# Trainium2, layer 0 of a two-layer block: output projection joined to its norm by chunks, and the experts joined to the adding of their rows

## The chip, the cores and the metric

The kernel runs on the 8 cores of one Trainium2 chip. Cores 0 to 3 work on one image, cores 4 to 7 on the other. The metric is the device time of the slowest core in microseconds. Each core computes layer 0 for its whole image and layer 1 for a quarter of it, and nothing is exchanged between cores, so a microsecond saved in layer 0 is saved on every core.

## The reference, cut to what matters

Layer 0 is a softmax attention with a 3x3 depthwise convolution on its values, an output projection with bias and residual, and then a mixture of 8 experts of which each token uses 2:

```python
out = out + lepe
out = einsum('oc,bchw->bohw', w_proj, out) + b_proj      # output projection
x   = x + out                                            # residual
t   = to_tokens(x)
xn  = layernorm(layernorm(t))                            # outer norm, then the one inside the expert layer
w, idx = top_k(softmax(layernorm(t) @ Wr + br), 2), normalised
y_e = gelu((xn*ln_g[e] + ln_b[e]) @ W1[e] + b1[e]) @ W2[e] + b2[e]
t   = t + sum over the two chosen e of w[e] * y_e
```

An image has N = 2304 tokens of C = 256 channels. Channels lie on the 128 partitions in CT = 2 halves. Layer 1 follows (another attention, then 8 dense experts) and isn't touched.

## The kernel before, in words

The program is a row of stages. Each stage is one block: five instruction streams (TensorE, VectorE, ScalarE, GpSimd and SyncE), each with its own hand-written order, tied by semaphores. A stage ends with a barrier of all five, which the profile shows as a release by L114 (the block's own line), and its buffers in SBUF and PSUM are given back.

The 2304 tokens are worked on in NCH = 6 chunks of CH = 384, and each chunk is SUB = 3 tiles of 128 tokens (TT = 18 tiles in all). Around the change the stages are these:

1. `softmax_attention` leaves its result in `out_cm`. Its last work is a row of GpSimd additions at L1018.
2. `project_out` (L1420). For each chunk and each half `m` of the output channels TensorE makes two fp32 matmuls of 384 columns into one of four PSUM banks (L1449), and VectorE adds bias and residual into `x_cm` (L1466).
3. `layer_norm` (L159). GpSimd clears `b1_rows` (L344), then adds the two channel halves of each chunk (`both`, L346). TensorE makes the mean by a matmul with ones (L214). VectorE centres (L253), ScalarE squares (L326), VectorE adds the squares of both halves (L262), TensorE makes three small matmuls for the variance (L224), ScalarE takes roots (L313, L314), VectorE inverts (L266), TensorE spreads the result over the partitions (L235), VectorE normalises (L272), ScalarE rounds to fp16 (L332), and GpSimd makes the fp16 remainder of the first four chunks (L354), VectorE that of the last two (L278). The order of TensorE runs two chunks of means ahead. GpSimd has all six `both` first and the remainders behind them. SyncE starts the loads of small tables and, behind the clear, of the 8 MB of expert weights `raw` that the next stage wants.
4. `sort_tokens` (L1572). Router logits (L1505 first), choice of the two experts, ranks, tables, and the first indirect DMAs.
5. `sorted_experts` (L1841). The chosen rows are worked on in TILES = 26 tiles, 17 of them of 256 slots and 9 of 128. GpSimd issues indirect DMAs: gathers of rows (L1832), gathers of weights (L1874), and scatters of results into `y_tokens` in DRAM (L1881). TensorE turns the rows (L1909), makes hidden products (L154 to L156) and output products (L1934 to L1936), ScalarE the gelu (L1957) and its fp16 part (L1963), VectorE the remainder (L1991) and the copy out of PSUM (L1980). GpSimd's last act is to wait for both `y_stored` semaphores, which count the scatters.
6. `add_tokens` (L2172). GpSimd clears `weights` and `b2_rows` (L2204, L2206), VectorE copies the router weights in (L2256), TensorE turns them (L2216, 18 fp32 transposes) and ScalarE copies them out (L2237). SyncE waits for both clears, loads `b2_rows` and then fetches the two result rows of each tile of tokens (`picked`, L2200, 18 loads of 256 KB through a ring of 6). VectorE weighs the first row (L2244) and adds the second weighed (L2246) into `acc`, TensorE makes the b2 products (L2227, one of 384 columns for each half) and turns `acc` back to channels (L2229, three of 128 columns for each half), and VectorE adds to `x_cm` (L2252).
7. `layer_norm` of layer 1.

TensorE's order in `add_tokens` waits for the whole chunk's `combined` before the b2 products of that chunk.

Of the kernel before, what the change touches and what calls it, by code (L numbers as in the profile page):

```python
# [158 lines left out]
def layer_norm(core, src, hi, lo, norm_const, eps_tile, span=WHOLE, whole=None, add_back=False, again=None, fetch=(), weights=(), begun=(), clear=None):  # L159
# [11 lines left out]
    RING = 3  # L171
    with ExitStack() as ctx:
# [7 lines left out]
        var_ps = core.ps(ctx, "var_ps", [P, 2, 512])  # L180
# [3 lines left out]
                 "sqrt_loaded", "cleared")  # L184
        (both_ready, mean_ready, centred_ready, square_ready, squares_ready, var_ready, std_ready, first_ready,
         rstd_ready, spreaded, norm_ready, hi_ready, lo_ready, back_ready, ratio_ready, fetched, w_high, w_low,
         sqrt_loaded, cleared) = (core.sem(n) for n in names)
# [3 lines left out]
        tiles = [slice(c * SUB, (c + 1) * SUB) for c in range(NCH)]  # L191
        lo_on_pool = [not add_back and c not in (NCH - 2, NCH - 1) for c in range(NCH)]
# [15 lines left out]
        def _(pe):  # L208
# [7 lines left out]
            def variance(c):  # L216
                pe.wait_ge(squares_ready, c + 1)
                if c >= 2:

                    pe.wait_ge(std_ready, c - 1)  # L220
                    if again:
                        pe.wait_ge(first_ready, c - 1)
                for t in range(SUB):
                    mm = pe.matmul(var_ps[0:TP, c % 2, t:t + 1], both_squares[:, c % 2, t * TP:(t + 1) * TP], mean_ones[:, 0:1],  # L224
                                   start=True, stop=True)
# [24 lines left out]
        def _(dve):  # L250
# [34 lines left out]

            for step in range(NCH + 3):
                if step < NCH:
                    centre(step)
# [18 lines left out]
        def _(act):  # L307
            def deviation(c):
                act.wait_ge(var_ready, c + 1)
                variances = var_ps[0:TP, c % 2, 0:SUB]  # L310
# [30 lines left out]
        def _(pool):  # L341

            if clear is not None:
                pool.memset(clear[:], 0.0).then_inc(cleared, 1)  # L344
            for c in range(NCH):
                pool.tensor_tensor(both[:, c], src[:, 0, chunk[c]], src[:, 1, chunk[c]], ALU.add).then_inc(both_ready, 1)  # L346
            for c in range(NCH):
# [4 lines left out]
                elif lo_on_pool[c]:  # L352
                    pool.wait_ge(hi_ready, c + 1)
                    pool.tensor_tensor(lo[:, :, chunk[c]], centred[:, :, chunk[c]], hi[:, :, chunk[c]],  # L354
                                       ALU.subtract).then_inc(lo_ready, 1)
# [1485 lines left out]
def sorted_experts(core, x_rows, w, w_in, w_dram, w_row, tile_bias, ident16, y_tokens, source_row, target_row, rows, rows_in):  # L1841
# [704 lines left out]
```

## Time and profile before

| | us |
|---|---|
| median of 3 runs | 1469.1 |
| lowest and highest of them | 1454.09, 1491.14 |
| the profiled execution | 1456.94 |
| its span, slowest core (core 5) | 1455.1 |
| spans of its 8 cores | 1426.3 to 1455.1 |
| granted TensorE clock, mean of each core | 0.913 to 0.925 |

The busy shares of the slowest core over the whole span are TensorE 86%, VectorE 61%, ScalarE 56% and GpSimd 54%. These are averages over stages with different limits. The change touches two places, at 681 to 731 us and at 1038 to 1083 us of the span, and has to be read there.

### The profile page before, as it was taken

How to read it: one execution, taken by the hardware profiler on the slowest of the kernel's cores; microseconds unless marked ns; L12 is line 12 of the kernel's file. 1: busy time of each engine (PE TensorE's matmuls, PEld its weight loads, DVE VectorE, ACT ScalarE, POOL GpSimd, SP SyncE). 2: the span in 40 equal slices, each digit the busy share in tenths (PEclk: the TensorE clock that was granted, in tenths of full speed). 3: DMA queues.
4: the chain of work that ended last, by engine and by line, in shares of the span. 5: the costliest groups of instructions: out<-in, count | busy, mean ns of one | idle time of the engine just before them, and what ended most of it. 6: DMA issues, size and time to landing. Idle time of an engine off the chain costs nothing. (4 is left out here: it accounts for less than half of the span.)

```text
span 1455.1 us, 48755 instructions; the slowest of 8 cores (1426.3 to 1455.1 us)
## 1 busy us (share of the span) xinstructions
PE 1244.5 (86%) x21443; PEld 953.4 (66%) x21443; DVE 882.8 (61%) x1597; ACT 816.4 (56%) x1338; POOL 791.7 (54%) x559
## 2 busy tenths in 40 slices
PE   5868999999999999996887999999578479798697
PEld 4542577867876776774545887888556268586566
DVE  3437888778877887751573444444266646465468
ACT  3322688788777888883344665556226535353134
POOL 3023479889777888884314434343213499930164
PEclk8886999999999999998777999999888789999779
DMA  4256122332223322220465776877053732720030
GB/s 119 88 154 136 37 74 70 108 95 71 74 70 108 96 74 70 70 94 6 153 265 187 257 262 220 271 226 260 23 176 96 202 88 61 152 56 24 1 102 31
DMA packets 86932, 171.93 MB, mean 118 GB/s; under 512 B 12296, under 2 KB 69400, under 8 KB 81088
## 3 DMA queue, kind: packets, MB, share of 16 engines
q1 hardware_dynamic: 78848, 103.01, 24.6%
q0 software_dynamic: 7872, 65.81, 13.6%
q8 instruction: 168, 2.75, 0.8%
q14 instruction: 44, 0.36, 0.1%
HBM read 130.66 MB, written 38.01 MB: 116 GB/s over the span
## 5 line engine op out<-in xcount | busy, mean ns | idle before, releaser
L976 DVE TENSOR_REDUCE part_max<-m_ps 128x1 f32<-128x512 f32 (+1 forms) x720 | 417.3, 631 | 114.9 <-PE m_ps L803 112.8
L949 ACT ACTIVATE prob<-s_ps 128x1024 f32<-128x1024 f32 x324 | 330.8, 1026 | 97.6 <-PE s_ps L822 96.7
L1058 POOL TENSOR_TENSOR prob<-prob 128x1024 f32<-128x1024 f32 x108 | 256.7, 2384 | 117.4 <-ACT prob L949 96.9
L803 PE MATMUL m_ps<-ks,qs 96*32 96x512 f16 (+1 forms) x2880 | 272.4, 373 | 14.0 <-DMA ks<-qk_scratch 11.3
L822 PE MATMUL s_ps<-qs,ks 128*32 128x256 f16 x5184 | 224.8, 275 | 15.0 <-ACT prob L949 9.0
L834 PE MATMUL acc_ps<-prob,vs 128*32 128x256 f32 x2592 | 222.3, 382 | 0.6 <-ACT taken_sb L887 0.3
L822 PEld LDWEIGHTS s_ps<-qs,ks 128*32 128x32 f16 x5184 | 169.4, 97 | 63.6 <-ACT prob L949 12.9
L1957 ACT ACTIVATE h<-h_ps,tile_bias 128x256 f32<-128x256 f32 (+1 forms) x208 | 88.6, 426 | 100.1 <-PE h_ps L156 68.2
L1991 DVE TENSOR_TENSOR hl<-h,hh 128x256 f16<-128x256 f32 (+1 forms) x208 | 78.8, 379 | 107.9 <-ACT hh L1963 98.1
L803 PEld LDWEIGHTS m_ps<-ks,qs 96*32 96x32 f16 x2880 | 105.2, 97 | 54.8 <-DVE part_max L976 25.8
L834 PEld LDWEIGHTS acc_ps<-prob,vs 128*32 128x32 f32 x2592 | 100.8, 110 | 46.5 <-ACT taken_sb L887 6.4
L1322 ACT ACTIVATE kept<-s_ps 128x768 f32<-128x768 f32 x90 | 73.0, 812 | 93.6 <-PE s_ps L1251 93.6
L1355 DVE TENSOR_SCALAR kept<-s_ps 128x768 f32<-128x768 f32 x90 | 86.0, 957 | 60.5 <-PE s_ps L1251 60.5
L1251 PE MATMUL s_ps<-qs,ks 124*32 124x192 f16 x2880 | 105.4, 250 | 14.7 <-DMA ks<-in_penalties 7.5
L154 PE MATMUL h_ps<-x,w 128*128 128x256 f16 (+1 forms) x416 | 101.9, 258 | 15.0 <-ACT h L1957 14.1
L1266 PE MATMUL acc_ps<-kept,vs 128*32 128x192 f32 x1440 | 102.1, 330 | 5.4 <-issue 4.8
L156 PE MATMUL h_ps<-x,w 128*128 128x256 f16 (+1 forms) x416 | 101.6, 257 | 0.0
L155 PE MATMUL h_ps<-x,w 128*128 128x256 f16 (+1 forms) x416 | 101.5, 257 | 0.0
L1251 PEld LDWEIGHTS s_ps<-qs,ks 124*32 124x32 f16 x2880 | 84.8, 97 | 24.6 <-issue 15.8
L1936 PE MATMUL y_ps<-w,hl 128*128 128x256 f16 x344 | 95.0, 276 | 1.3 <-issue 1.1
L1934 PE MATMUL y_ps<-w,hh 128*128 128x256 f16 x344 | 95.2, 277 | 1.1 <-issue 1.1
L1935 PE MATMUL y_ps<-w,hh 128*128 128x256 f16 x344 | 95.1, 276 | 0.0
(314 smaller groups left out, 2532.3 us busy)
## 6 DMA issues: line engine op xcount, KB each, us to landing
raw<-in_L_ffn_W SPq DMA_DIRECT2D x24, 1024.0 KB, 9.2
w_scratch<-parts SPq DMA_DIRECT2D x16, 1024.0 KB, 5.1
ks<-in_penalties SPq DMA_DIRECT2D x12, 504.0 KB
ks<-qk_scratch SPq DMA_DIRECT2D x9, 576.0 KB, 9.2
v_scratch<-v_tok SPq DMA_DIRECT2D x12, 384.0 KB, 3.0
picked<-y_tokens SPq DMA_DIRECT2D x18, 256.0 KB, 4.2
w_in<-in_L_ffn_w SPq DMA_DIRECT2D x16, 256.0 KB, 3.1
qs<-qk_scratch SPq DMA_DIRECT2D x54, 64.0 KB, 6.6
```

The lines of the kernel that those rows point to most:

```text
L154: pe.matmul(out, w_hi, x_hi, start=first, stop=False)
L155: pe.matmul(out, w_hi, x_lo, start=False, stop=False)
L156: return pe.matmul(out, w_lo, x_hi, start=False, stop=last)
L803: mm = pe.matmul(m_ps[quarter * HD:(quarter + 1) * HD, n % BANKS, 0:size], qs[unit % Q_RING][0:3 * HD, h, first:first + HD], ks[unit // Q_ ...
L822: mm = pe.matmul(s_ps[i % 2][quarter * HD:(quarter + 1) * HD, h], ks[unit // Q_UNITS][:, h, first:first + HD], qs[unit % Q_RING][:, h], st ...
L834: mm = pe.matmul(acc_ps[h * HD:(h + 1) * HD, 0:QB], vs[unit // Q_UNITS][:, kt, h * HD:(h + 1) * HD], prob[:, i % PROBS, h], start=kt == 0, ...
L949: act.activation(prob[:, i % PROBS], s_ps[i % 2][:], ACT.Exp, scale=SCALE).then_inc(weighed, 1)
L976: dve.tensor_reduce(part_max[:, b, h * Q_TILES + tile, run:run + 1], m_ps[:, n % BANKS, 0:KEY_RUNS[run][1]], AX.X, ALU.max).then_inc(item_ ...
L1058: pool.tensor_tensor(prob2[:, pair % 2], prob[:, i % PROBS], prob[:, (i + 1) % PROBS], ALU.add).then_inc(paired, 1)
L1251: mm = pe.matmul(out.rearrange("p (b t) -> p b t", b=OWN_ROWS // BAND), ks[p % 2][:, h, key:key + CELL], queries_of(qs[g][:, h], block), s ...
L1266: mm = pe.matmul(acc_ps[h * HD:(h + 1) * HD, p % 2, 0:QUERIES], vs[g][:, row * CELLS + col, h * HD:(h + 1) * HD], kept[:, n % KEPT, h], st ...
L1934: pe.matmul(out, hh[:, b, m, tok], w2(j % W_RING, 0, m), start=m == 0, stop=False)
```

## The change

Four edits, all in layer 0.

**The projection goes into the norm (`front`).** `project_out` is no longer called for layer 0. `layer_norm` gets the projection's weights, bias and input and makes the projection chunk by chunk on TensorE (`project_chunk`) and VectorE (`add`), in its own order. For the PSUM banks that `y_ps` takes, the rings of `mean_ps` and `rstd_ps` go from 3 to 2 and `var_ps` from 2 to 1. GpSimd waits for the chunk's `added` before each `both`, and does the remainder of chunk c - 4 behind `both` of chunk c, for c from 4. The clear, the small tables and the loads of `raw` are now in the stage that starts with the projection.

**The adding of rows goes into the experts' stage.** `add_tokens` is gone. Its clears stand in GpSimd's order behind the first gathers, its copies of `comb` in VectorE's order at tile 1, its load of `b2_rows` at the start on SyncE. The wait for `y_stored` moves from GpSimd to SyncE, which fetches `picked` right behind it. The turning of the weights comes behind the last output products on TensorE.

**Weighing moves.** The first row is weighed by ScalarE (Copy with a scale) in place of VectorE.

**Order on TensorE.** The b2 products of a chunk stand ahead of the wait for its `combined`.

Buffers: `out_cm` is allocated first, and the two weight buffers `w` of the sort stage come to lie where it was, so that the norm can still read it.

```diff
 def layer_norm(...)
-    RING = 3
+    RING = 2 if front else 3
+        y_ps = core.ps(ctx, "y_ps", [P, CT, 512]) if front else None
...
             def variance(c):
                 pe.wait_ge(squares_ready, c + 1)
-                if c >= 2:
-                    pe.wait_ge(std_ready, c - 1)
+                kept = 1 if front else 2
+                if c >= kept:
+                    pe.wait_ge(std_ready, c - kept + 1)
...
+            def project_chunk(c):
+                weight, _, o_cm = front
+                for m in range(CT):
+                    if c:
+                        pe.wait_ge(added, CT * (c - 1) + m + 1)
+                    for k in range(CT):
+                        mm = pe.matmul(y_ps[:, m, 0:CH], weight[:, k, m * P:(m + 1) * P], o_cm[:, k, chunk[c]], start=k == 0, stop=k == CT - 1)
+                    mm.then_inc(projected, 1)
+            if front:
+                project_chunk(0)
             for c in range(min(2, NCH)):
+                if front:
+                    project_chunk(c + 1)
                 mean(c)
             for c in range(NCH):
+                if front and c + 3 < NCH:
+                    project_chunk(c + 3)
                 if c + 2 < NCH:
                     mean(c + 2)
                 variance(c)
...
+            def add(c):
+                _, bias, _ = front
+                for m in range(CT):
+                    dve.wait_ge(projected, CT * c + m + 1)
+                    x = src[:, m, chunk[c]]
+                    dve.scalar_tensor_tensor(out=x, in0=y_ps[:, m, 0:CH], scalar=bias[:, m:m + 1], in1=x, op0=ALU.add, op1=ALU.add).then_inc(added, 1)
+            if front:
+                add(0)
             for step in range(NCH + 3):
+                if front and step + 1 < NCH:
+                    add(step + 1)
                 if step < NCH:
                     centre(step)
...
             for c in range(NCH):
+                if front:
+                    pool.wait_ge(added, CT * (c + 1))
                 pool.tensor_tensor(both[:, c], ...).then_inc(both_ready, 1)
+                if front and c >= 4:
+                    lower(c - 4)
 def sorted_experts(...)
+        @block.sync
+        def _(sp):
+            sp.wait_ge(cleared, 2)
+            sp.dma_start(b2_rows[0:E, :], b2).then_inc(b2_in, 16)
+            for b in range(2):
+                sp.wait_ge(y_stored[b], ...)
+            for t in range(TT):
+                if t >= PICKED:
+                    sp.wait_ge(combined, t - PICKED + 1)
+                sp.dma_start(picked[:, t % PICKED], ...).then_inc(fetched[t % PICKED], 16)
...
+            pool.memset(weights[:], 0.0).then_inc(cleared, 1)
+            pool.memset(b2_rows[:], 0.0).then_inc(cleared, 1)
             for j in range(TILES):
...
                 scatter(j)
-            for b in range(2):
-                pool.wait_ge(y_stored[b], ...)
...
             output_products(TILES - 1)
+            (transposes of `weights` into x_ps, as in add_tokens)
+            pe.wait_ge(b2_in, 16)
+            for c in range(NCH):
+                pe.wait_ge(w_ready, c + 1)
+                if c >= 2:
+                    pe.wait_ge(added, c - 1)
+                for k in range(CT):
+                    pe.matmul(h_ps[:, c % 2 * CT + k, 0:CH], b2_rows[:, k * P:(k + 1) * P], turned_weights[:, c], start=True, stop=False)
+                pe.wait_ge(combined, SUB * (c + 1))
+                for k in range(CT):
+                    for t in range(SUB):
+                        mm = pe.matmul(h_ps[:, c % 2 * CT + k, t * P:(t + 1) * P], acc[:, c * SUB + t, k * P:(k + 1) * P], ident[:], start=False, stop=t == SUB - 1)
+                mm.then_inc(summed, 1)
...
+            for t in range(TT):
+                act.wait_ge(fetched[t % PICKED], 16 * (t // PICKED + 1))
+                act.activation(acc[:, t], picked[:, t % PICKED, 0], ACT.Copy, scale=slot_weight[:, 0, t:t + 1]).then_inc(weighed, 1)
```

## Rows read from the trace of the kernel before

**Rows 1.** The page: the granted TensorE clock in 40 slices of the span

```profile
PEclk8886999999999999998777999999888789999779
```

**Rows 2.** Stretches: busy us (instructions) of each engine, granted clock, DMA share, GB/s

```profile
681.00:703.00 22.00, 19.29 (x48) 10.37 (x48) 7.42 (x12) 0.00 (x0) 0.07 (x1) 0.85 0.00 1
703.00:717.00 14.00, 10.14 (x28) 6.81 (x29) 6.58 (x10) 5.47 (x10) 7.53 (x7) 0.56 0.52 164
717.00:731.00 14.00, 9.43 (x63) 8.22 (x62) 11.75 (x19) 7.74 (x16) 6.58 (x4) 0.74 0.97 333
...
1038.50:1042.00 3.50, 0.17 (x2) 0.00 (x0) 0.42 (x1) 0.00 (x0) 1.73 (x2) 1.00 0.28 112
1042.00:1051.00 9.00, 0.00 (x0) 0.00 (x0) 0.00 (x0) 0.00 (x0) 0.00 (x0) 0.53 0.00 0
```

The columns of engines are TensorE's matmuls, its weight loads, VectorE, ScalarE and GpSimd.

**Rows 3.** Timeline, projection to logits: start us, us, engine, line, what

```profile
681.42 8.44 PE L1449 MATMUL y_ps<-out_cm,w_proj 128*128 128x384 f32 x16 [10.77 <-PEq L114]
...
689.89 0.62 DVE L1466 SCALAR_TENSOR_TENSOR x_cm<-y_ps,b_proj,x_cm 128x384 f32<-128x384 f32 x1 [0.67 <-PE y_ps L1449]
...
700.88 0.62 DVE L1466 SCALAR_TENSOR_TENSOR x_cm<-y_ps,b_proj,x_cm 128x384 f32<-128x384 f32 x1 [0.67 <-PE y_ps L1449]
702.17 0.62 DVE L1466 SCALAR_TENSOR_TENSOR x_cm<-y_ps,b_proj,x_cm 128x384 f32<-128x384 f32 x1 [0.67 <-PE y_ps L1449]
...
707.56 0.95 DVE L253 TENSOR_TENSOR centred<-x_cm,mean_ps 128x768 f32<-128x768 f32 x1 [4.78 <-PE mean_ps L214]
...
719.28 0.81 PE L214 MATMUL mean_ps<-both,ones 128*128 128x384 f32 x2
...
720.35 0.95 DVE L253 TENSOR_TENSOR centred<-x_cm,mean_ps 128x768 f32<-128x768 f32 x1
720.51 0.91 PE L235 MATMUL rstd_ps<-ident,rstd 128*128 128x128 f32 x6
...
726.12 1.64 POOL L354 TENSOR_TENSOR xl<-centred,xh 128x768 f16<-128x768 f32 x1 [0.34 <-ACT xh L332]
...
730.87 0.17 PE L1505 MATMUL l_ps<-wr,xh 128*128 128x8 f16 x1 [3.57 <-PEq L114]
```

**Rows 4.** Timeline, last scatter to the last addition of `add_tokens`

```profile
1039.53 0.97 POOL L1881 DMA_INDIRECT y_tokens<-y,target_row  x1 [0.27 <-issue]
1051.31 2.02 POOL L2204 MEMSET weights<- 128x2304 f32 x1 [10.81 <-POOLq L114]
...
1053.60 4.63 PE L2216 MATMUL w_ps<-ident,weights 128*128 128x128 f32 x18 [14.94 <-DVE weights L2256]
...
1054.09 18.63 SPq L2200 DMA_DIRECT2D picked<-y_tokens  x18
...
1057.00 0.35 DVE L2244 TENSOR_SCALAR acc<-picked,slot_weight 128x256 f32<-128x256 f32 x1 [3.03 <-DMA picked<-y_tokens]
...
1059.29 0.35 DVE L2244 TENSOR_SCALAR acc<-picked,slot_weight 128x256 f32<-128x256 f32 x1 [0.64 <-DMA picked<-y_tokens]
...
1067.31 0.81 PE L2227 MATMUL t_ps<-turned_weights,b_rows 128*128 128x384 f32 x2
1067.95 0.83 PE L2229 MATMUL t_ps<-ident,acc 128*128 128x128 f32 x6
...
1081.76 0.96 DVE L2252 TENSOR_TENSOR x_cm<-t_ps,x_cm 128x768 f32<-128x768 f32 x1 [2.14 <-PE t_ps L2229]
```

**Rows 5.** Groups by line, 770 to 1083 us: busy us, mean ns, idle before

```profile
L1963 ACT ACTIVATE hh<-h 128x256 f16<-128x256 f32 (+1 forms) x208 | 78.9, 379 | 8.0
...
L1881 POOL DMA_INDIRECT y_tokens<-y,target_row x43 | 42.6, 992 | 39.2 <-DVE y L1980 30.3 <-issue 8.9
...
L1832 POOL DMA_INDIRECT in_rows<-x_rows,source_row x41 | 40.2, 982 | 13.7 <-issue 10.8 <-POOLq L114 2.9
...
L1874 POOL DMA_INDIRECT w<-w_scratch,w_row x24 | 22.9, 956 | 115.0 <-PE y_ps L1936 114.5 <-issue 0.5
...
L2246 DVE SCALAR_TENSOR_TENSOR acc<-picked,slot_weight,acc 128x256 f32<-128x256 f32 x18 | 8.7, 484 | 0.6
```

More of the change, by code:

```diff
@@ L156, in split_matmul, with layer_norm @@
     return pe.matmul(out, w_lo, x_hi, start=False, stop=last)
-def layer_norm(core, src, hi, lo, norm_const, eps_tile, span=WHOLE, whole=None, add_back=False, again=None, fetch=(), weights=(), begun=(), clear=None):
+def layer_norm(core, src, hi, lo, norm_const, eps_tile, span=WHOLE, whole=None, add_back=False, again=None, fetch=(), weights=(), begun=(), clear=None, front=None):
     nc = core.nc
@@ L191, in layer_norm @@
         tiles = [slice(c * SUB, (c + 1) * SUB) for c in range(NCH)]
+        var_at = [(slice(0, TP), 0, slice(0, SUB)) if front else (slice(0, TP), b, slice(0, SUB)) for b in range(2)]
         lo_on_pool = [not add_back and c not in (NCH - 2, NCH - 1) for c in range(NCH)]
@@ L1980, in take_y, with combine, add @@
                 dve.tensor_copy(y[:, j % 2, 0:made].rearrange("p h c -> p (h c)"), y_ps[:, j % 2, 0:made * C]).then_inc(y_ready, 1)
+            def combine(t):
+                dve.wait_ge(weighed, t + 1)
+                dve.scalar_tensor_tensor(out=acc[:, t], in0=picked[:, t % PICKED, 1], scalar=slot_weight[:, 1, t:t + 1],
+                                         in1=acc[:, t], op0=ALU.mult, op1=ALU.add).then_inc(combined, 1)
+            def add(c):
+                dve.wait_ge(summed, c + 1)
+                x_of = x_cm[:, :, c * CH:(c + 1) * CH]
+                dve.tensor_tensor(x_of, h_ps[:, c % 2 * CT:(c % 2 + 1) * CT, 0:CH], x_of, ALU.add).then_inc(added, 1)
             take_x(0)
@@ L1985, in _ @@
                     take_x(j + 1)
+                if j == 1:
+                    dve.wait_ge(cleared, 1)
+                    for c in range(NCH):
+                        dve.tensor_copy(weights[:, c * SUB:(c + 1) * SUB, 0:E], comb[:, c * SUB:(c + 1) * SUB, :]).then_inc(weights_set, 1)
                 if j >= 2:
@@ L1994, in _ @@
             take_y(TILES - 1)
+            for c in range(NCH):
+                for t in range(c * SUB, (c + 1) * SUB):
+                    combine(t)
+                if c:
+                    add(c - 1)
+            add(NCH - 1)
 def dense_experts(core, x_cm, xh, xl, comb, w1, b1, w2, b2, ident, ident16, one, out, out_stored):
@@ L2346, in metaformer @@
             core.end_phase()
-            project_out(core, x_cm, w_proj, small["b_proj"], CT, o_cm=out_cm[:].rearrange("p (k t) -> p k t", k=CT))
-            core.end_phase()
         with ExitStack() as ctx:
+            w = [core.sb(ctx, "w", [P, 4 * W_RUN], F16) for _ in range(W_AHEAD)]
             comb = core.sb(ctx, "comb", [P, TT, E])
@@ L2356, in metaformer @@
             tile_bias = core.sb(ctx, "tile_bias", [P, TILES, HIDDEN // P])
-            w = [core.sb(ctx, "w", [P, 4 * W_RUN], F16) for _ in range(W_AHEAD)]
             w_in = [nc.alloc_semaphore(name=f"w_in_ring{n}") for n in range(W_RING)]
@@ L2373, in metaformer @@
                     for e in range(E)] + [
-                    (raw[:, e], ins["L0_ffn_W1"][e].rearrange("(k p) h -> p k h", p=P), raw_in[e // SIDE]) for e in range(E)], clear=b1_rows)
+                    (raw[:, e], ins["L0_ffn_W1"][e].rearrange("(k p) h -> p k h", p=P), raw_in[e // SIDE]) for e in range(E)], clear=b1_rows,
+                    front=(w_proj, small["b_proj"], out_cm[:].rearrange("p (k t) -> p k t", k=CT)))
                 core.end_phase()
```

139 lines of the change are left out of this document (43 added, 96 removed).

## The prediction, as it was put on record

> **What bounds the kernel now.** The sum below is made against the profiled execution: a span of 1455.1 us in a time of 1456.94. The median of the three runs is 1469.1, or 0.8% above it, so I work out a ratio and put it on both. Shares over the whole span don't help here. The change touches two short places, so after the page's row of granted clock [rows 1] I cut these places into stretches [rows 2] and read their timelines [rows 3, 4] and the groups by line [rows 5].
>
> In the first place no engine is full for long. During the projection (681 to 703) TensorE is busy 19.3 of 22 us while VectorE does 7.4 us of additions and ScalarE and GpSimd do nothing. In the norm behind it (703 to 731) TensorE has 19.6 us of 28, at a granted clock of 0.56 and then 0.74, VectorE 18.3, ScalarE 13.2, GpSimd 14.1. It is a chain: fill, run, drain. The last addition of the projection starts at 702.17, the first centring of the norm at 707.56, so 5.4 us go by with a new stage's fill, and the last centring starts at 720.35 while the logits start at 730.87, so 10.5 us are the drain [rows 3]. The stage is bound by dependencies. That is what overlapping can take.
>
> The second place has a hole that the stage's own work doesn't explain. GpSimd ends the issue of the last scatter at 1040.5. The DMA engines move bytes up to 1042 and none from 1042 to 1051, and no engine computes there [rows 2]. The next GpSimd instruction, the clear, starts at 1051.31, 10.81 us after the issue, released by GpSimd's own queue at the block's end [rows 4]. So of the 10.8 us about 1.5 are the scatter, and some 9 are GpSimd's closing of a block in which it issued 108 indirect DMAs (41 row gathers, 24 weight gathers, 43 scatters, [rows 5]). Nobody needs that closing but the barrier. Behind it stand in series: clear 2.0, copies, and only then the first load of `picked` at 1054.09.
>
> **The change part by part.**
>
> *Front: projection inside the norm.* TensorE becomes the busy engine until the last mean. Its pieces at full clock: one half of a chunk's projection 1.29 us (700.88 to 702.17), a mean 0.64 (an fp32 product of 384 columns, as 1067.31 to 1067.95, [rows 4]), a variance 0.6 (719.28 to 720.51, less that mean), a spread 0.75 (inside the 0.91 shown) [rows 3]. A crossing from TensorE to VectorE takes 0.4 (719.28 and 0.64 to 720.35). By the new order, ahead of and with the sixth mean stand 12 halves, 6 means, 3 variances and 2 spreads: 12 x 1.29 + 6 x 0.64 + 3 x 0.6 + 2 x 0.75 = 15.5 + 3.8 + 1.8 + 1.5 = 22.6 us. The clock starts at its lower level, since TensorE did nothing for 10.8 us before. At full clock the fourth addition would start at 681.42 + 4 x 1.29 + 0.4 = 687.0, and it starts at 689.89, so the warming costs 2.9 us [rows 3]. The sixth `both` now stands behind the remainder of chunk 0 on GpSimd (1.64, [rows 3]). By the orders, chunk 0 is normalised about when the sixth chunk is added, so I put the sixth mean 1.0 us late. It is then done at 681.4 + 22.6 + 2.9 + 1.0 = 707.9, and its centring starts 0.4 later at 708.3, where it was 720.35. The drain behind that centring has the same instructions in the same order and I keep its 10.5 us: logits at 718.8 in place of 730.9. Gain 12.1 us.
>
> VectorE's work up to there, 7.4 us of additions and some 11 of norm, fits under 27 us of TensorE. Costed at nothing: the table load of ScalarE and the 1.8 us clear, which now lie under the first projections; and the loads of `raw`, which start 22 us earlier while the DMA engines idle (share 0.00 in 681 to 703, [rows 2]). The smaller rings (2 means, 1 variance bank) make variance c wait for both roots of chunk c - 1. Those are a whole chunk older while TensorE is the bound, so 0; in the drain it may be up to 0.3 us for each of the last two chunks. Bounds of this part: above, no late sixth mean and half the warming, 14; below, each of five chunks held up by two crossings of 0.4, 8.
>
> *Rear: adding inside the experts' stage.* Added early: two clears of 2.3 us in GpSimd's order, which stands idle 115 us ahead of its 24 weight gathers [rows 5]; six copies of 24 columns on VectorE at tile 1. I take 0 for all; at most 1 us, were VectorE the bound there. Behind the clears waits the gather for tile 4, three tiles ahead of its use; uncovered they would cost 2.3.
>
> At the end SyncE waits for the scatters itself. I put their landing at 1042.0 [rows 2], the first load of `picked` at 1042.1 in place of 1054.09. The weights are turned by TensorE meanwhile: 18 transposes, 4.6 us at low clock [rows 4], done about 1044 with the first b2 products, under the wait for data. First data 2.9 us behind the issue (1054.09 to 1057.00) gives 1045.0, the third tile 5.2 us behind it (1059.29) gives 1047.3 [rows 4]. ScalarE's weighing of 128x256 isn't in the trace; the nearest row is its copy of the same size, 0.38 mean over two sizes [rows 5]; I take 0.42 (bounds 0.35, as VectorE had it, and 0.5). With VectorE's 0.48 [rows 5] and a crossing, the first chunk is combined at 1048.4.
>
> From there TensorE needs, per channel half and chunk, 0.64 for the b2 product and 0.67 for the turning (both stand for 384 columns; 1067.31 to 1067.95, [rows 4]; the second is my value for the same columns in six pieces). Before, a chunk was paced by VectorE: three times 0.35 + 0.48 and one addition of 0.96, some 3.3 us. Now VectorE has 2.4 and TensorE 2.6, and TensorE sets the pace: 6 x 1.34 + 5 x 1.28 (the first b2 products are ahead) = 14.4 us. It comes from an idle 4 us, and idle TensorE had a mean clock of 0.53 in 1042 to 1051 [rows 2], so I add the same 2.9 us for warming: 1048.4 + 14.4 + 2.9 = 1065.7, then 0.2 and 0.96 for the last addition: 1066.9. Before, it ended at 1082.7. Gain 15.8 us: 12.0 from the earlier fetch, the rest from the faster pace, less a later warming. The loads could pace it too: 18 at some 0.9 us each (the first three in 5.2 less 2.9 us, 1.15 each, are the slowest) from 1045.0 end at 1060.3, and the end would be 1063.7. Bounds: 19 (no warming) and 12 (nothing but the earlier fetch). GpSimd's closing of 9 us starts at 1040.5 and ends near 1050, under this work; if that cover were gone it would cost them in full.
>
> *Sum.* 12.1 + 15.8 = 27.9 us. 1456.9 becomes 1429.0, a ratio of 0.981, and the median of 1469.1 becomes 1441.
>
> **The rivals.**
>
> *A, the front runs by latency.* Each chunk's chain crosses engines ten times, and orders written by hand make one late link hold the next chunk. For it: the norm before ran 12.8 us from first to last centring for six chunks with TensorE not full. Against: the new order runs three projections ahead. With each of six chunks held up by 0.85 us the front gains 7 and the total is 22.8, time 1446.
>
> *B, the 9 us go elsewhere.* What GpSimd spends at 1042 to 1051 would be the change from DMA work to computing instructions, paid again when the next stage asks it for `both`. Then 9 of the 27.9 return and the time is 1450; in that case the change does not do what it says of the hole. For it: the hole is followed by GpSimd's clear. Against: the release is the block's end, ahead of the clear, and GpSimd is in other places quick to start. The Trainium skill, GPSIMD Engine Reference, Instruction dispatch, says that the first call to a freshly loaded routine pays about 6 us with no visible instruction; by that the estimate of what returns would be 6 and not 9, and no row here shows such a load by itself.
>
> *C, both pipelines run at their floor.* Loads pace the rear, the clock stays at its upper level: gains 13 and 19, total 32, time 1437.
>
> *D, slower.* TensorE's clock. The experts' stage ran at 1.00 in nearly all of its slices [rows 1]. If the tighter stages ahead left it at the lower level, each microsecond of its matmul work would cost one more. From 28 us of such work at the lower level on the gain is gone, and from 57 us on the kernel is over 2% slower, 1500 say. Against: in both places read here the clock was back before the stage ended (0.85 over the projection, [rows 2]).
>
> **How the numbers follow.** Forecast 0.52, A 0.14, B 0.10, C 0.18, D 0.03, anything else 0.03. The forecast's own range is 1436 to 1446. The range for 8 in 10 reaches from below C, for runs whose level is that of the profiled execution rather than of the median (1456.9 less 32 is 1425), to B and a little over: 1425 to 1455. A change of 2%, about what a measurement of this kernel can tell from none, is 29.4 us. The forecast is 1.5 us short of it, so I give 0.4 of its chance to faster by over 2%, and C wholly: 0.21 + 0.18 = 0.39, with a little of the rest 0.40. Slower by over 2%: 0.03. Within: 0.57.
>
> **What would show it.** In the profile after: logits about 37.5 us behind the start of the first projection (before 49.5); TensorE nearly full until the sixth mean; the first load of `picked` 2.6 us behind the start of the last scatter (before 14.6); the last addition to `x_cm` starts some 26.5 us behind that start (before 42.2); no wait of `both` in layer 1's norm on GpSimd (against B). The forecast is wrong if the drain behind the last centring is longer than 12 us, if the fetch of `picked` starts later than 1 us behind the scatter's last byte, or if the turning of `acc` takes over 20 us for six chunks.

## The result and the profile after

| | before | after |
|---|---|---|
| median of the timed runs, us | 1471.1 | 1449.1 |
| ratio, with its 95% interval | 1 | 0.987 [0.984, 0.990] |
| first projection to logits, us | 44.1 to 44.2 on four cores, 49.1 to 49.5 on four | 41.1 to 41.2 on all eight |
| of it, up to the last centring | 33.3 to 33.6, or 38.5 to 38.9 | 28.6 to 29.1 |
| of it, the drain | 10.3 to 10.8 | 12.1 to 12.5 |
| the experts' stage, first gather to last scatter, cores 0 to 3 | 248.2 to 250.0 | 247.4 to 248.7 |
| the same, cores 4 to 7 | 258.1 to 269.9 | 266.8 to 328.4 |
| last scatter to first load of `picked` | 14.6 | 2.5 |
| last scatter to last addition | 42.0 to 42.5 on six cores, 39.6 on two | 25.2 to 26.9 |

The ratio is worth 19.4 us of 1471, 15 to 23 by its interval. The change is faster than before, by less than 2%. The time of 1449.1 is 8 us above the forecast of 1441, outside its own range of 1436 to 1446 and inside the wide one of 1425 to 1455.

The profiled execution after is a long one (a span of 1492.8 us), as some of the kernel before are too (up to 1688.5), because cores 4 and 5 took 306.7 and 328.4 us for the experts' stage, so I read core 2, on the other die. Apart from these two cores, the experts' stage takes 8 to 22 us longer on cores 4 to 7 than on cores 0 to 3, before and after alike. What lengthens it there stays open; the slowest core, which sets the time, is one of these in both profiled executions.

```profile
core 2: 1427.1 us, clock 0.926
...
core 5: 1492.8 us, clock 0.910
die 0 (median of its cores): 1422.0 us, clock 0.926
```

The page's row of granted TensorE clock (core 5) keeps its 9s in the experts' stage but for one slice, as in [rows 1]. On cores 0 to 3 the mean over the stage is 0.98 before and 0.98 to 0.99 after.

```profile
PEclk8886999999999999998779999998997879899779
```

**The front.** Stretches of core 2 after (columns as in [rows 2]): up to 707, up to the gap, the gap, and the drain.

```profile
693.50:707.00 13.50, 13.50 (x37) 7.85 (x38) 6.65 (x10) 3.14 (x4) 4.77 (x4) 0.87 0.47 143
707.00:718.30 11.30, 10.59 (x53) 7.48 (x51) 9.05 (x16) 3.98 (x10) 2.22 (x3) 1.00 1.00 322
718.30:722.10 3.80, 1.38 (x4) 0.84 (x4) 0.34 (x1) 0.43 (x1) 2.36 (x2) 0.86 1.01 317
722.10:734.60 12.50, 8.96 (x42) 8.67 (x42) 8.64 (x14) 5.86 (x12) 4.93 (x3) 0.63 0.38 150
```

TensorE is busy all of the first 13.5 us and 10.6 of the next 11.3. Then comes a stretch of 3.8 us with 1.4 of work, and behind it the drain at a granted clock of 0.63. The timeline of core 2 shows what the gap waits for:

```profile
693.50 7.19 PE L248 MATMUL y_ps<-out_cm,w_proj 128*128 128x384 f32 x16 [10.76 <-PEq L114]
...
713.20 0.92 DVE L290 TENSOR_TENSOR centred<-centred,rstd_ps 128x768 f32<-128x768 f32 x1
...
716.67 0.92 PE L238 MATMUL rstd_ps<-ident,rstd 128*128 128x128 f32 x6
716.85 0.26 ACT L343 ACTIVATE std<-var_ps,eps_squared 128x3 f32<-128x3 f32 x1 [3.29 <-PE var_ps L227]
...
717.15 0.84 ACT L362 ACTIVATE xh<-centred 128x768 f16<-128x768 f32 x1
...
718.08 1.64 POOL L377 TENSOR_TENSOR xl<-centred,xh 128x768 f16<-128x768 f32 x1 [5.30 <-ACT xh L362]
719.67 0.99 POOL L382 TENSOR_TENSOR both<-x_cm 128x384 f32<-128x384 f32 x1
720.72 1.38 PE L216 MATMUL mean_ps<-both,ones 128*128 128x384 f32 x2 [3.13 <-POOL both L382]
...
722.14 0.95 DVE L271 TENSOR_TENSOR centred<-x_cm,mean_ps 128x768 f32<-128x768 f32 x1 [3.50 <-PE mean_ps L216]
723.03 1.63 PE L238 MATMUL rstd_ps<-ident,rstd 128*128 128x128 f32 x6
...
734.63 0.17 PE L1541 MATMUL l_ps<-wr,xh 128*128 128x8 f16 x1 [3.57 <-PEq L114]
```

Read it from the sixth mean (720.72) backwards. It had waited 3.13 us for the sixth `both`. That stood on GpSimd behind the remainder of chunk 0 (718.08), which waited 5.30 us for ScalarE's `xh`. Chunk 0 was normalised from 713.20 on, but ScalarE made its `xh` only at 717.15: in its order the roots of chunk 2 stand ahead of it, and they waited for that chunk's variance until 716.85. So a link of chunk 0, needed only at the end, holds up the last link of the critical chain by way of chunk 2. Six spreads took 0.92 us ahead of the gap and 1.63 behind it. That TensorE has to wait at all comes from GpSimd's order, which experiment 3 tests; that ScalarE's order makes the wait so long is read from these rows alone. Against [rows 3], the last centring is 28.6 us behind the first projection in place of 38.9, and the logits 41.1 in place of 49.5.

**The rear.** Timeline of core 2 after, last scatter to the next stage's first `both`; it answers to [rows 4].

```profile
1022.11 0.97 POOL L1940 DMA_INDIRECT y_tokens<-y,target_row  x1 [0.30 <-issue]
...
1024.59 15.86 SPq L1916 DMA_DIRECT2D picked<-y_tokens  x18
1027.44 0.51 ACT L2051 ACTIVATE acc<-picked,slot_weight 128x256 f32<-128x256 f32 x1 [2.64 <-DMA picked<-y_tokens]
...
1030.15 0.51 ACT L2051 ACTIVATE acc<-picked,slot_weight 128x256 f32<-128x256 f32 x1 [2.21 <-DMA picked<-y_tokens]
...
1031.94 2.93 PE L2026 MATMUL h_ps<-ident,acc 128*128 128x128 f32 x12 [6.37 <-DVE acc L2072]
...
1036.15 1.50 PE L2026 MATMUL h_ps<-ident,acc 128*128 128x128 f32 x12
1037.49 1.46 PE L2022 MATMUL h_ps<-turned_weights,b_rows 128*128 128x384 f32 x4
...
1040.32 0.96 DVE L2078 TENSOR_TENSOR x_cm<-h_ps,x_cm 128x768 f32<-128x768 f32 x1 [0.49 <-PE h_ps L2026]
...
1042.95 0.96 DVE L2078 TENSOR_TENSOR x_cm<-h_ps,x_cm 128x768 f32<-128x768 f32 x1 [0.49 <-PE h_ps L2026]
...
1048.21 0.96 DVE L2078 TENSOR_TENSOR x_cm<-h_ps,x_cm 128x768 f32<-128x768 f32 x1 [1.67 <-PE h_ps L2026]
1049.48 4.80 POOL L382 TENSOR_TENSOR both<-x_cm 128x384 f32<-128x384 f32 x5 [26.40 <-POOLq L114]
```

The first load of `picked` starts 2.48 us behind the start of the last scatter, where it was 14.56. From the third addition on each follows the last in 2.63 us and waits for TensorE. The first turning takes 2.93 us, later ones 1.50, and the four b2 products behind the first turning take 1.65, later ones 1.46. On cores 0, 3, 6 and 7 these b2 products take 2.77 as well, so that the warming costs 1.6 us on core 2 and about 3 on those four. The last addition starts 26.1 us behind the scatter. The next stage's first `both` starts 0.31 us behind the end of that addition, so nothing is paid there that the kernel's time shows.

### The profile page after: what moved, and what is told of

It is laid out like the page before. It is cut to its first block and busy times, and to the rows that moved or that the text cites. A ratio compares the mean times of both kernels' runs of the same rounds, so it can differ in the third digit from the quotient of the medians.

```text
span 1492.8 us, 48739 instructions; the slowest of 8 cores (1410.0 to 1492.8 us)
## 1 busy us (share of the span) xinstructions
PE 1259.3 (84%) x21443; PEld 969.4 (65%) x21443; DVE 875.4 (59%) x1579; ACT 828.2 (55%) x1356; POOL 791.6 (53%) x559
## 5 line engine op out<-in xcount | busy, mean ns | idle before, releaser
L839 PE MATMUL m_ps<-ks,qs 96*32 96x512 f16 (+1 forms) x2880 | 277.7, 373 | 13.5 <-DMA ks<-qk_scratch 11.6
L858 PE MATMUL s_ps<-qs,ks 128*32 128x256 f16 x5184 | 228.0, 275 | 15.1 <-ACT prob L985 9.1
L870 PE MATMUL acc_ps<-prob,vs 128*32 128x256 f32 x2592 | 225.5, 382 | 0.3 <-ACT taken_sb L923 0.3
L858 PEld LDWEIGHTS s_ps<-qs,ks 128*32 128x32 f16 x5184 | 173.9, 97 | 61.1 <-ACT prob L985 13.9
L154 PE MATMUL h_ps<-x,w 128*128 128x256 f16 (+1 forms) x416 | 102.8, 261 | 61.1 <-ACT h L2039 50.7
L839 PEld LDWEIGHTS m_ps<-ks,qs 96*32 96x32 f16 x2880 | 108.8, 97 | 52.8 <-DVE part_max L1012 25.8
L870 PEld LDWEIGHTS acc_ps<-prob,vs 128*32 128x32 f32 x2592 | 104.7, 110 | 43.5 <-ACT taken_sb L923 6.4
L1933 POOL DMA_INDIRECT w<-w_scratch,w_row x24 | 22.7, 946 | 177.3 <-PE y_ps L1995 176.8
L156 PE MATMUL h_ps<-x,w 128*128 128x256 f16 (+1 forms) x416 | 102.7, 260 | 0.0
L155 PE MATMUL h_ps<-x,w 128*128 128x256 f16 (+1 forms) x416 | 102.6, 260 | 0.0
L1993 PE MATMUL y_ps<-w,hh 128*128 128x256 f16 x344 | 101.8, 296 | 0.0
L1994 PE MATMUL y_ps<-w,hh 128*128 128x256 f16 x344 | 101.3, 294 | 0.5 <-issue 0.5
L1995 PE MATMUL y_ps<-w,hl 128*128 128x256 f16 x344 | 101.1, 294 | 0.0
```

Of the source, the lines that this page charges most:

```text
L154: pe.matmul(out, w_hi, x_hi, start=first, stop=False)
L155: pe.matmul(out, w_hi, x_lo, start=False, stop=False)
L156: return pe.matmul(out, w_lo, x_hi, start=False, stop=last)
L839: mm = pe.matmul(m_ps[quarter * HD:(quarter + 1) * HD, n % BANKS, 0:size], qs[unit % Q_RING][0:3 * HD, h, first:first + HD], ks[unit // Q_ ...
L858: mm = pe.matmul(s_ps[i % 2][quarter * HD:(quarter + 1) * HD, h], ks[unit // Q_UNITS][:, h, first:first + HD], qs[unit % Q_RING][:, h], st ...
L870: mm = pe.matmul(acc_ps[h * HD:(h + 1) * HD, 0:QB], vs[unit // Q_UNITS][:, kt, h * HD:(h + 1) * HD], prob[:, i % PROBS, h], start=kt == 0, ...
```

## The experiments

Each of the three groups ran on a chip of its own, with runs of the kernel before beside it. Ratios are against those. "Front" is first projection to logits, "rear" is last scatter to last addition, over the cores. Experiments 4 to 8 have one or two timed executions each, so only their stages are used.

**1. The front alone.** The changed norm with the projection in it; the experts' stage and `add_tokens` as before.

```
-            sorted_experts(..., x_cm, core.sb(ctx, "acc", [P, TT, C]), ident, comb, ins["L0_ffn_b2"], slot_weight)
+            sorted_experts(...)
+            core.end_phase()
+            acc = core.sb(ctx, "acc", [P, TT, C])
+            add_tokens(core, x_cm, acc, ident, comb, ins["L0_ffn_b2"], slots=(y_tokens, slot_weight))
```

> Only the front: the projection inside the norm; experts and add_tokens as before. The prediction gives this part 12.1 us (ratio 0.992) with the start of the projection to the logits at 37.5 us. The trace after shows that stretch at 41.1 us on all cores where the kernel before has 44.1 on four cores and 49.2 on the other four; by that reading the gain is 3.0 us on some cores and 8.1 on others, and the ratio lies between 0.9945 and 0.998, 5.5 us in the mean. If the two parts help or hurt each other, this stretch will not be 41.1 here.

Measured: 0.9913 [0.9861, 0.9965]; front 41.1 to 41.2 on every core, rear unchanged at 38.9 to 42.6. The median lies under the expected 0.9945 to 0.998, and its interval reaches into that range. The front stage is 41.1 us with or without the rear's change, so the two parts neither help nor hurt each other.

**2. The rear alone.** The projection and the norm as before, the experts' stage as changed: the same edit the other way round.

```
-            sorted_experts(...)
-            core.end_phase()
-            acc = core.sb(ctx, "acc", [P, TT, C])
-            add_tokens(core, x_cm, acc, ident, comb, ins["L0_ffn_b2"], slots=(y_tokens, slot_weight))
+            sorted_experts(..., x_cm, core.sb(ctx, "acc", [P, TT, C]), ident, comb, ins["L0_ffn_b2"], slot_weight)
```

> Only the rear: the adding of rows inside the experts' stage; projection and norm as before. Last scatter to last addition in 26 us in place of 42.2, so 16 us less and a ratio of 0.989. If the whole of the measured 0.987 came from here, the front would be worth about 3 us. The rival that GpSimd's 9 us are paid again by the next stage expects its first addition of layer 1's norm some 9 us behind the start of that stage, and a ratio of 0.995.

Measured: 0.983 [0.9759, 0.9901]; first load of `picked` 2.5 us behind the scatter, rear 25.1 to 27.2, front 44.1 to 44.2 on all cores but one (49.5). The next stage's `both` starts 0.31 us behind the last addition and not some 9 behind the stage's start, against the rival. The two parts by their medians, 12.8 and 25 us, are more than the stages show (5.5 and 15.5 in the mean over the cores of the first profiles); both intervals hold the stages' values, and the stages are the finer measure.

**3. The remainders behind.** The changed kernel, with GpSimd making all six `both` before any remainder.

```
                 pool.tensor_tensor(both[:, c], src[:, 0, chunk[c]], src[:, 1, chunk[c]], ALU.add).then_inc(both_ready, 1)
-                if front and c >= 4:
-                    lower(c - 4)
-            for c in range(NCH - 4 if front else 0, NCH):
+            for c in range(NCH):
```

> The changed kernel with one order altered on GpSimd: all six additions of channel halves first, the four remainders behind them, as the kernel before had it. Theory: in the changed kernel the sixth addition stands behind the remainder of chunk 0, whose fp16 part ScalarE makes only behind its wait for the variance of chunk 2; TensorE so idles 3.1 us, its clock falls, and the drain runs at the lower level. Then here: first projection to last centring 25.3 us (28.6 in the changed kernel), drain 10.7 (12.5), start of projection to logits 36 (41.1), 5 us less. Rival: the clock falls in the drain whatever goes before, since TensorE has little to do there; then only the 3.3 us go and the stretch is 37.8. Rival: the remainders, now all at the end, become the last thing the stage waits for, and the stretch stays above 40.

Measured: 0.9774 [0.9748, 0.98]; front 34.8 to 39.5, on most cores 36 to 37. Timeline and stretches of its core 4:

```profile
681.84 7.14 PE L248 MATMUL y_ps<-out_cm,w_proj 128*128 128x384 f32 x16 [10.77 <-PEq L114]
...
704.62 1.00 POOL L382 TENSOR_TENSOR both<-x_cm 128x384 f32<-128x384 f32 x1 [3.56 <-DVE x_cm L309]
...
705.71 0.88 PE L216 MATMUL mean_ps<-both,ones 128*128 128x384 f32 x2
...
706.36 1.65 POOL L377 TENSOR_TENSOR xl<-centred,xh 128x768 f16<-128x768 f32 x1 [0.74 <-ACT xh L362]
...
706.89 0.94 DVE L271 TENSOR_TENSOR centred<-x_cm,mean_ps 128x768 f32<-128x768 f32 x1
...
716.65 0.17 PE L1539 MATMUL l_ps<-wr,xh 128*128 128x8 f16 x1 [3.80 <-PEq L114]
```

```profile
681.80:706.90 25.10, 25.07 (x95) 16.28 (x96) 16.03 (x27) 7.46 (x14) 8.34 (x8) 0.93 0.77 279
706.90:716.70 9.80, 5.01 (x41) 4.46 (x41) 8.76 (x15) 5.98 (x13) 6.03 (x4) 0.97 0.51 167
```

On core 4 the sixth `both` waits for the addition only, TensorE is busy for all 25.1 us, and the last centring starts 25.05 us behind the first projection, where it was 28.64. The clock in the drain is 0.97, and the drain takes 9.8 us in place of 12.5.

Core 4 is the best of the eight. TensorE is busy without a gap up to the last centring on all of them, so the wait is gone everywhere. That centring comes after 25.0 to 26.2 us on six cores, and after 27.9 and 28.7 on cores 6 and 7, whose clock up to there was 0.82 and 0.79. The drain takes 9.8 us on cores 0, 1 and 4 (clock 0.97 to 1.00), 11.4 on cores 2, 3 and 5 (0.61 to 0.62), and 11.7 and 10.8 on cores 6 and 7 (0.57 and 0.66). Core 2, for one:

```profile
685.80:711.00 25.20, 25.20 (x96) 16.30 (x96) 16.07 (x27) 7.41 (x14) 8.29 (x8) 0.93 0.73 227
711.00:722.40 11.40, 7.29 (x40) 6.59 (x41) 8.84 (x15) 5.94 (x13) 5.99 (x4) 0.61 0.65 256
```

So the one edit takes the wait away on every core, and the low clock of the drain on three of eight. The mean front is 37.0, or 4.2 us less than in the changed kernel; 36 was expected. The rival that the clock falls in the drain whatever goes before is refuted for some cores and not for the others.

**4. The wait on SyncE.** The kernel before, with nothing changed but which queue waits for the scatters at the block's end. It asks whether GpSimd's idle time is a wait for data.

```
+        @block.sync
+        def _(sp):
+            for b in range(2):
+                sp.wait_ge(y_stored[b], 16 * halves_through(TILES - 1 - (TILES - 1 - b) % 2, 2))
...
                 scatter(j)
-            for b in range(2):
-                pool.wait_ge(y_stored[b], 16 * halves_through(TILES - 1 - (TILES - 1 - b) % 2, 2))
```

> The kernel before with one thing altered: the wait for the scatters stands on SyncE and not on GpSimd; the adding stays a stage of its own. If GpSimd spends a fixed 9 us closing a block with indirect DMAs, the clear of the next stage starts some 9.2 us behind the end of the last issue in place of 10.8, since the closing no longer stands behind the scatter's landing. If the hole were the wait for the scatter, it would end with the landing, 1.5 us behind the issue, or stay at 10.8.

Measured, on core 4 and alike on the others:

```profile
1015.02 0.97 POOL L1886 DMA_INDIRECT y_tokens<-y,target_row  x1 [0.30 <-issue]
...
1025.11 2.02 POOL L2207 MEMSET weights<- 128x2304 f32 x1 [9.13 <-POOLq L114]
```

The idle time was 10.81 with the wait [rows 4] and is 9.13 without. So 9.1 us are not a wait for the scatters, and they begin with the end of the issue, not with the landing.

**5. VectorE weighs.** The changed kernel with the first product of each tile on VectorE, as before.

```
-            for t in range(TT):
-                act.wait_ge(fetched[t % PICKED], 16 * (t // PICKED + 1))
-                act.activation(acc[:, t], picked[:, t % PICKED, 0], ACT.Copy, scale=slot_weight[:, 0, t:t + 1]).then_inc(weighed, 1)
...
             def combine(t):
+                dve.wait_ge(fetched[t % PICKED], 16 * (t // PICKED + 1))
+                dve.tensor_scalar(acc[:, t], picked[:, t % PICKED, 0], slot_weight[:, 0, t:t + 1], None, ALU.mult).then_inc(weighed, 1)
```

> The changed kernel with one thing undone: VectorE weighs the first row again, as before. Theory: in the changed kernel TensorE paces the rear at 2.63 us a chunk; with VectorE doing 0.35 + 0.48 for each tile and 0.96 for the chunk the pace goes back to some 3.2, so the last addition starts 28.5 us behind the start of the last scatter (26.0 in the changed kernel). Rival: the loads of picked pace the rear, and it stays at 26.

Measured: rear 26.2 to 28.0, mean 27.0, which is 1.0 more than the changed kernel's 26.0 and 1.5 less than I expected. VectorE does set the pace, 3.22 us from addition to addition (core 4):

```profile
1027.99 0.96 DVE L2077 TENSOR_TENSOR x_cm<-h_ps,x_cm 128x768 f32<-128x768 f32 x1
...
1031.21 0.95 DVE L2077 TENSOR_TENSOR x_cm<-h_ps,x_cm 128x768 f32<-128x768 f32 x1
...
1034.43 0.95 DVE L2077 TENSOR_TENSOR x_cm<-h_ps,x_cm 128x768 f32<-128x768 f32 x1
...
1037.65 0.95 DVE L2077 TENSOR_TENSOR x_cm<-h_ps,x_cm 128x768 f32<-128x768 f32 x1
...
1039.43 0.96 DVE L2077 TENSOR_TENSOR x_cm<-h_ps,x_cm 128x768 f32<-128x768 f32 x1 [0.83 <-PE h_ps L2026]
```

The last step is only 1.78 us. VectorE combines a chunk ahead of each addition, so at the end nothing but the turning is left. I had multiplied the slower pace by all the chunks. Three steps that take 0.59 us longer, less the 0.85 that the last step is shorter than 2.63, make 0.9.

**6. The b2 products behind the wait.** The changed kernel, with TensorE's products of b2 moved from ahead of the wait for `combined` to behind it.

```
+                pe.wait_ge(combined, SUB * (c + 1))
                 for k in range(CT):
                     pe.matmul(h_ps[:, c % 2 * CT + k, 0:CH], b2_rows[:, k * P:(k + 1) * P], turned_weights[:, c], start=True, stop=False)
-                pe.wait_ge(combined, SUB * (c + 1))
```

> The changed kernel with one thing undone: the b2 products of a chunk stand behind the wait for its combined rows, as before. TensorE then has the products of chunk 0 between the first combined chunk and its turning; they and what follows run at the lower clock. Expected 26.0 + 1.3 to 2.6 = 27.3 to 28.6 us from the start of the last scatter to the last addition. If TensorE doesn't pace the rear, no change.

Measured: rear 26.9 to 28.6, mean 27.7, as expected. The first b2 products now lie on the path, and at the low clock (core 4; at the high clock the four take 1.46):

```profile
1025.90 2.90 PE L2023 MATMUL h_ps<-turned_weights,b_rows 128*128 128x384 f32 x4 [7.21 <-DVE acc L2072]
```

**7. Only the early fetch.** Experiments 5 and 6 in one kernel: VectorE weighs, and the b2 products stand behind the wait.

```
+                pe.wait_ge(combined, SUB * (c + 1))
                 for k in range(CT):
...
+                dve.tensor_scalar(acc[:, t], picked[:, t % PICKED, 0], slot_weight[:, 0, t:t + 1], None, ALU.mult).then_inc(weighed, 1)
```

> The changed kernel with both of these undone, so that of the rear only the early fetch (12.1 us from 14.6 to 2.5) and the early turning of the router weights are left. If the gain of 16 us is 12 of earlier fetch and 4 of faster pace, the last addition starts 30 us behind the start of the last scatter (42.2 before, 26.0 in the changed kernel).

Measured: rear 28.7 to 30.4, mean 29.6. By the means over the cores (41.6 before, 26.0 in the changed kernel), 12.0 of the rear's 15.5 us are thus the earlier fetch and 3.5 the faster pace.

**8. Fewer indirect DMAs.** The kernel before, with the 24 later weight loads as plain loads on SyncE, so that GpSimd issues 84 indirect DMAs in place of 108. They fetch expert j mod 8, so the tiles 2 to 25 are computed with other experts' weights. It asks what the closing depends on.

```
+        @block.sync
+        def _(sp):
+            for j in range(W_AHEAD, TILES):
+                if j >= W_RING:
+                    sp.wait_ge(y_made, halves_before(j - W_RING + 1))
+                sp.dma_start(w[j % W_RING][:], w_dram[j % E * P:(j % E + 1) * P, :]).then_inc(w_later[j % W_RING], 16)
...
-                if j + W_RING < TILES:
-                    load_weights(j + W_RING)
```

> The kernel before with 24 of the 108 indirect DMAs of the experts' stage taken off GpSimd: the weights of tiles 2 to 25 come by plain loads on SyncE, of expert j mod 8 for tile j, so the experts' output is left wrong. From the end of the last scatter's issue to the next stage's clear it takes 10.81 us in the kernel before, of which 1.5 is the landing and 9.2 the closing. If the closing grows with the number of indirect DMAs in the stage (it took some 2.2 with the 4 of the sort stage, so about 0.067 us for each), it is 1.6 shorter here: 9.2 in all. If it is a fixed cost of the stage, 10.8 stays.

Measured, core 4 and alike on the others:

```profile
1020.18 0.97 POOL L1882 DMA_INDIRECT y_tokens<-y,target_row  x1 [0.30 <-issue]
...
1030.35 2.02 POOL L2204 MEMSET weights<- 128x2304 f32 x1 [9.20 <-POOLq L114]
```

9.20 in place of 10.81, with the wait for the landing in both: 1.6 us less for 24 DMAs fewer, or 0.067 us each. By a straight line, which is an estimate from two points, 108 of them make 7.2 of the 9.1 us. Behind the 4 indirect DMAs of the sort stage the same gap is 2.8 us on the core where it is shortest, and not the 2.2 that I had taken, so the line is a rough one.

**9. The changed kernel again.** No edit; it is the measure for the next two.

> The changed kernel itself, beside the next two on one chip, so that they can be compared with it. Start of projection to logits 41.1 us, last scatter to last addition 26, ratio 0.987 by the measurement so far; the record's ratio was 0.981.

Measured: 0.9899 [0.9859, 0.9939]; front 41.1 to 41.2, rear 24.6 to 26.6.

**10. The remainders behind, again.** The kernel of experiment 3 on this chip.

> The changed kernel with the four remainders behind all additions of channel halves on GpSimd, as before in this study. If its ratio of 0.977 against 0.987 came from the 5 us of this order alone, here it should be 0.0035 under the changed kernel's own ratio; more than 0.006 would be the chip's spread or something else in that run.

Measured: 0.9856 [0.9785, 0.9927], 0.0043 under the changed kernel, and a front of 34.5 to 37.8, in the mean 35.8. The drain takes 9.8 us on six cores (clock 0.95 to 1.00) and 11.4 on two (0.62 and 0.66). The intervals of the two ratios overlap. That it is faster than the changed kernel is shown by the stages on both chips, not by the times on this one.

**11. A warm TensorE.** Experiment 10's kernel with eight fp32 products that nobody reads, ahead of the wait for the first combined chunk.

```
+                if c == 0:
+                    pe.wait_ge(w_ready, NCH)
+                    for _ in range(8):
+                        pe.matmul(x_ps[:, 0, 0:CH], b2_rows[:, 0:P], turned_weights[:, 0], start=True, stop=True)
                 pe.wait_ge(combined, SUB * (c + 1))
```

> The last one with eight idle fp32 products of 384 columns on TensorE, whose result nobody reads, between the first b2 products and the wait for the first combined chunk: 5.1 us of work in an idle stretch of 6.4 us. Theory: in the changed kernel the clock falls in that stretch and the first turning and the next b2 products take twice their time (2.7 us for 1.34); kept busy, it stays up, and the last addition starts 1.5 to 2.5 us earlier than in the last kernel, 24 us behind the start of the last scatter. Rival: the loads then pace the rear, and it gains under 0.5 us.

Measured: 0.9838 [0.9795, 0.9881], a median of 1440.9, the fastest here; rear 23.8 to 25.3. Core 4 of this kernel, and then of experiment 10's:

```profile
1002.68 5.32 PE L2024 MATMUL x_ps<-turned_weights,b_rows 128*128 128x384 f32 x16
...
1008.66 1.60 PE L2028 MATMUL h_ps<-ident,acc 128*128 128x128 f32 x12 [0.66 <-DVE acc L2074]
```

```profile
1014.96 2.93 PE L2024 MATMUL h_ps<-ident,acc 128*128 128x128 f32 x12 [5.23 <-DVE acc L2070]
```

The same twelve products take 1.60 us behind work and 2.93 behind 5.2 us of idleness, and it is 1.5 to 1.6 against 2.93 on all eight cores. The rear's mean is 24.4 against experiment 10's 26.2, or 1.7 us less, as expected. The ratio is 0.0018 under experiment 10's, far inside both intervals.

## Why the prediction was right or wrong

The direction and both mechanisms held; the size did not: 27.9 us were forecast and 19.4 [15, 23] came. The miss is in the front. It was to gain 12.1 us and gained 3.0 on four cores and 8.1 on the others.

**TensorE's work up to the sixth mean, 22.6 and 2.9 for warming: held.** Without a late mean the sum puts the last centring 25.9 us behind the first projection. With that lateness gone it was 25.0 to 26.2 on six cores of experiment 3 and 24.7 to 26.4 on all eight of experiment 10, in the mean 25.6.

**"I put the sixth mean 1.0 us late": the step that failed.** The last centring came 28.6 to 29.1 us behind the start against 25.6 in experiment 10, so the lateness was 3.1 us, which is the 3.13 that TensorE waited. I had sized it by when chunk 0 is normalised. That came early enough (713.20). What I did not follow is ScalarE's order between the normalising and the remainder: `xh` of chunk 0 stood behind the roots of chunk 2. A wait has to be followed through each queue that its producer's inputs pass, and I followed GpSimd's alone.

**"I keep its 10.5 us" for the drain: failed too.** It took 12.1 to 12.5 us. With TensorE idle for some 3 us ahead of it, the drain ran at a granted clock of 0.50 to 0.64 on all 24 cores of the changed kernel and of experiments 1 and 9. With TensorE full ahead of it (experiments 3, 10 and 11) it ran at 0.95 to 1.00 in 9.8 us on 17 cores of 24, and at 0.57 to 0.66 in 10.8 to 11.7 us on 7. So the idle time goes with the low clock, but it isn't its only cause, and what decided on those 7 cores stays open. I had said what would be late next, but not that the idle time changes the price of the work behind it. The front's 41.1 us against the forecast 37.4 are 1.8 us up to the last centring (2.1 more lateness, less 0.3 by which TensorE's work was put too long) and 1.9 in the drain.

**The time before the change, 49.5 us: one core's value taken for the kernel's.** The profiled page is of the slowest core, 5, and its front was a slow one. Core 0 of the same execution before, timeline and stretch:

```profile
680.02 6.89 PE L1449 MATMUL y_ps<-out_cm,w_proj 128*128 128x384 f32 x16 [10.76 <-PEq L114]
...
713.32 0.95 DVE L253 TENSOR_TENSOR centred<-x_cm,mean_ps 128x768 f32<-128x768 f32 x1
...
724.13 0.17 PE L1505 MATMUL l_ps<-wr,xh 128*128 128x8 f16 x1 [3.57 <-PEq L114]
```

```profile
703.00:717.00 14.00, 12.65 (x69) 8.78 (x69) 12.13 (x21) 8.99 (x19) 8.39 (x8) 0.88 0.82 310
```

44.1 us with a clock of 0.88 here, 49.5 with 0.56 on core 5 [rows 2, 3]. Four cores of eight had the one and four the other, 46.7 in the mean, so 2.8 us of the forecast's 12.1 were not there to be won. The mean over cores is 5.5 us for the front; with 15.5 for the rear that is 21.0, which the measured interval holds. In the other profiled executions with the old front (experiments 2, 4 and 8) 18 cores of 24 had 44.1 to 44.3. Over all four the front's mean is 45.7, so that the change won 4.6 there, and 20.1 with the rear.

**The rear, 15.8 us: near, 15.5 measured in the mean over the cores.** The first load 2.48 us behind the scatter (forecast 2.6), the pace 2.63 (2.6), the end 26.1 (26.5). Inside it the terms missed by a little, either way. The warming was taken at 2.9 us. It is 1.43 in the first turning on every core and 0.2 to 1.3 in the next b2 products, some 2.4 in the mean with what is left in the second turning. The first chunk, taken as combined 6.3 us behind the first fetch, was so after 6.5 us in the mean of the cores and 7.3 on core 2; ScalarE's weighing took 0.51 in place of 0.42. That the earlier fetch is 12.0 of it, the rest the pace, is shown by experiment 7: 12.0 and 3.5.

**"Nobody needs that closing but the barrier": shown.** Experiment 4 removes the only wait of GpSimd behind its last scatter and 9.1 us stay; experiment 8 removes a part of its DMAs and a part of the closing goes with them. In the changed kernel no row shows the closing, since GpSimd's next instruction is `both`, which waits for the adding for over 26 us anyway. It lies under that work.

**Rival B (the 9 us go elsewhere): refuted.** In the next stage `both` starts 0.31 us after its data is ready, on all cores. That alone would leave room for a change to computing hidden in the 26 us before it. But in the changed kernel GpSimd also passes from indirect DMAs to its clear inside the experts' stage (core 2), and the clear follows the issue at once:

```profile
780.97 0.98 POOL L1933 DMA_INDIRECT w<-w_scratch,w_row  x1 [0.30 <-issue]
781.94 2.04 POOL L1947 MEMSET weights<- 128x2304 f32 x1
```

The Trainium skill, GPSIMD Engine Reference, Instruction dispatch, says that the first call of a freshly loaded routine costs about 6 us without a visible instruction. This passage from DMA issuing to a clear shows no such load; whether a routine was freshly loaded there, no row tells.

**Rival A (the front by latency): the wrong mechanism near the right size.** It forecast that each chunk is held up by a little. In the trace TensorE is full until one chunk is held up by much. Its 7 us are nearer to the 5.5 than my 12.1. **Rival C:** not reached by the change (the clock did not stay up), but its front, 13 us, is about what experiment 3's order gives against core 5 (49.5 less 37.0 is 12.5). **Rival D (the clock over the experts' stage): refuted**, 247.4 to 248.7 us at 0.98 to 0.99 after on cores 0 to 3, 248.2 to 250.0 at 0.98 before; cores 6 and 7 took 266.8 and 269.1 after, 266.1 and 267.7 before.

**The chances.** Faster by over 2% had 0.40, within 2% had 0.57, and within it was. The 0.40 leaned on a forecast of 27.9 us, close under 2%, and so on core 5's slow front as every core's.

## What to carry to other kernels

When two pipelines are laid over each other, list every engine's new order and follow the last chunk's chain through all of them. Work that is needed only at the end (here the remainders) belongs behind the last link that feeds the bound engine. Before costing what a stage loses, compare it over all cores, since the page shows only the slowest; and where an engine issues many indirect DMAs, put work of other engines behind its last one without a barrier between.

## What the runs showed of the hardware

- GpSimd does not let the next block start at once behind a block in which it issued indirect DMAs: 9.1 us after 108 of them, some 7.5 after 84 (9.20 less the 1.7 of landing that experiment 4 took off 10.81), from the end of the last issue on. It is no wait for the scatters' data, and only the block's end waits for it.
- The same code ran its front in 44.1 to 44.2 us on four cores and 49.1 to 49.5 on four in one execution, with granted clocks of 0.90 against 0.75 to 0.76 up to the last centring.
- Some 3 us of idleness in a stage in which TensorE had been full were followed by a clock of 0.50 to 0.64 in the drain on 24 cores of 24. Without them it was 0.95 to 1.00 on 17 cores and 0.57 to 0.66 on 7, in a drain in which TensorE had work for 5.0 of 9.8 us at the high clock. Twelve transposing products at 2.93 us against 1.50 are the two levels, 1.2 and 2.4 GHz.
- Six loads of 256 KB queued together: the first had landed 2.85 us behind its issue, the second on the same core 5.56 us behind it and on the seven others 3.7 to 4.5 us, by the start of ScalarE's weighing.
